# Two attention layers and a mixture of experts on one core: the low part of the query and key split moved within the causal unit

**Trace summary.** How to read it: one execution, slowest core, us unless ns; L and a number is a source line. 1 busy time by engine, 2 the same in 40 slices (tenths; PEclk the granted TensorE clock), 3 DMA queues, 4 the chain that set the end, 5 groups by cost and what they waited for, 6 DMA issues and landing times.

```text
span 739.5 us, 20439 instructions
## 1 busy us (share of the span) xinstructions
PE 620.1 (84%) x7679; PEld 380.0 (51%) x7679; DVE 564.7 (76%) x1265; ACT 463.2 (63%) x774; POOL 420.5 (57%) x646
## 2 busy tenths in 40 slices
PE   3568998989988879898988888898968999999960
PEld 1333444444544444344434444444423999999960
DVE  2565688788778898989898989888864678766665
ACT  3036676676676656676777776766776667655534
POOL 5026566677667452424655565566684765765663
PEclk9568999999999999999999999999997999999995
DMA  6746645645725517263544445351112133432665
GB/s 200 190 112 121 171 112 124 173 120 116 181 86 110 149 41 181 51 163 59 161 88 147 102 139 112 120 130 54 27 60 63 59 84 75 98 93 73 126 118 170
DMA packets 59004, 84.31 MB, mean 114 GB/s; under 512 B 7848, under 2 KB 48272, under 8 KB 55836
## 3 DMA queue, kind: packets, MB, share of 16 engines
q1 hardware_dynamic: 52284, 68.78, 36.9%
q0 software_dynamic: 6336, 13.71, 7.8%
q10 hardware_dynamic: 288, 0.52, 0.2%
HBM read 43.55 MB, written 37.17 MB: 109 GB/s over the span
## 4 chain that ended last, share of the span: by engine, by line
PE 50%; DVE 16%; ACT 10%; DMA 9%; issue 8%; POOL 4%; SPq 3%; POOLq 0%; ACTq 0%; DVEq 0%
PE side_ps L1502 10%; PE pair_ps L1651 8%; PE pair_ps L1663 8%; ACT probs L762 5%; DMA arena<-parts_dram 5%; PE pair_ps L1425 5%; DVE row_max L938 4%; PE pair_ps L1523 4%; PE side_ps L1562 2%; ACT parts L801 2%; DVE row_max L940 2%; PE pair_ps L1482 2%; DMA arena<-shift_t 2%; SPq L489 2%; POOL rows_dram L672 2%
## 5 line engine op out<-in xcount | busy, mean ns | idle before, releaser
L762 ACT ACTIVATE probs<-pair_ps 128x1024 f32<-128x1024 f32 x272 | 275.8, 1022 | 127.0 <-PE pair_ps L1425 125.3
L1502 PE MATMUL side_ps<-probs,v_aug 128*32 128x256 f32 (+3 forms) x2048 | 161.8, 411 | 9.1 <-POOL probs L660 4.0
L647 POOL TENSOR_SCALAR_AFFINE_SELECT probs<-probs 128x512 f32<-128x512 f32 x96 | 61.2, 637 | 113.1 <-ACT probs L762 112.1
L1425 PE MATMUL pair_ps<-arena 50*128 50x256 bf16 (+3 forms) x1024 | 107.7, 286 | 20.0 <-DMA arena<-shift_t 6.9
L889 ACT ACTIVATE arena<-pair_ps,arena 128x128 f32<-128x128 f32 x284 | 80.9, 368 | 56.3 <-PE pair_ps L1651 54.7
L929 DVE TENSOR_REDUCE row_max<-pair_ps 128x4 f32<-128x768 f32 x96 | 88.9, 950 | 28.5 <-PE pair_ps L1459 28.0
L713 POOL DMA_INDIRECT outputs_dram<-arena x71 | 71.8, 1011 | 44.6 <-DVE arena L1293 32.2
L938 DVE TENSOR_REDUCE row_max<-pair_ps 128x2 f32<-128x1024 f32 x64 | 76.8, 1219 | 9.3 <-PE pair_ps L1482 9.1
L1425 PEld LDWEIGHTS pair_ps<-arena 50*128 50x128 bf16 x1024 | 32.4, 95 | 99.6 <-issue 42.6
L1502 PEld LDWEIGHTS side_ps<-probs,v_aug 128*32 128x32 f32 x2048 | 48.1, 110 | 63.4 <-issue 37.4
L940 DVE TENSOR_REDUCE row_max<-pair_ps 128x8 f32<-128x1024 f32 x64 | 77.5, 1219 | 2.7 <-PE pair_ps L1482 2.7
(11 more groups left out here) (178 smaller groups left out, 1001.0 us busy)
## 6 DMA issues: line engine op xcount, KB each, us to landing
arena<-parts_dram SPq DMA_DIRECT2D x96, 192.0 KB
parts_dram<-parts SPq DMA_DIRECT2D x32, 384.0 KB
parts_dram<-parts SPq DMA_DIRECT2D x32, 256.0 KB
pack<-in_pack SPq DMA_DIRECT2D x8, 578.0 KB, 9.7
arena<-rows_dram SPq DMA_DIRECT2D x71, 65.0 KB, 1.9
parts_dram<-parts SPq DMA_DIRECT2D x32, 128.0 KB
arena<-parts_dram SPq DMA_DIRECT2D x32, 128.0 KB
resid<-outputs_dram POOLq DMA_DIRECT2D x6, 512.0 KB, 7.0
```

The lines of the kernel that those rows point to most:

```text
L762: nc.scalar.activation(probs[:, n % PROBS, :], pair_ps[RING_AT["score", n][0]][:, :, :].rearrange("p b t -> p (b t)"), ACT.Exp, scale=SCAL ...
L1425: last = nc.tensor.matmul(pair[:, r, col:col + width], k_st[u % STACKS][own, gs, j * P:(j + 1) * P], q_st[u % STACKS][own, gs, q0:q0 + wid ...
L1502: last = nc.tensor.matmul(o_ps[c * VHEAD:(c + 1) * VHEAD, q0:q0 + width], v_aug[u % 2][:, j, first:first + VHEAD], probs[:, slot, r * T + ...
```

**Timings so far.**

| quantity | before |
|---|---|
| median of 3 runs | 740.56 us |
| the profiled execution's own time, its span | 741.29 us, 739.5 us |
| PE (TensorE) busy | 620.1 us, 84% |
| DVE (VectorE) busy | 564.7 us, 76% |
| ACT (ScalarE) busy | 463.2 us, 63% |
| POOL (GpSimd) busy | 420.5 us, 57% |
| chain that ended last | PE 50%, DVE 16%, ACT 10%, DMA 9%, issue 8% |

**Reference program.**

```python
# x: (8, 512, 128), 16 heads of 8 channels
x = layernorm(x + local_attention(x))    # keys j with i - 128 <= j <= i
h = layernorm(x, ln1_g, ln1_b)
q, k, v = split(h @ w_qkv)
scores = where(causal, q @ k.T * 8 ** -0.5, min)
r = x + (softmax(scores) @ v) @ w_o
m = layernorm(r, ln2_g, ln2_b)
w, e = top_2(softmax(m @ w_gate))        # 8 experts, weights made to sum to 1
ffn = sum(w[e] * (gelu(m @ w1[e] + b1[e]) @ w2[e] + b2[e]))
out = layernorm(x + ffn + r)             # layernorm in float32
```

**Modification.** In causal iterations the call of `low_part` moves from step 2 to step 6 of VectorE's order, after the row maxima of that step. `low_at` keeps the old place for the start and for local iterations, so the low parts of units 10 to 15 move. The sync queue, the waits and all other engines' orders stay as they are.

```diff
 ADD_RESIDUAL = 14
+LOW_STEP = 6
...
+def low_at(it, k):
+
+    if it < 0 or layer(it) == LOCAL:
+        return project_at(it, k - 1)
+    return it + 2 if real(it + 2) and k == LOW_STEP else None
...
                     for u, m in MAXIMA.get((it, k), ()):
                         maximum(u, m)
-                    if project_at(it, k - 1) is not None:
-                        low_part(project_at(it, k - 1))
+                    if low_at(it, k) is not None:
+                        low_part(low_at(it, k))
                     if real(w) and k == MOMENTS[layer(w)]:
                         moments(w)
                         variances(w)
```

**Forecast.** The prediction took nearly full VectorE to bound the causal stage, with TensorE and ScalarE waiting on its row maxima; 1.62 us off less some 1.0 us paid again left about 0.6 us, six units 3.7 us: 736.9 us, range 731.5 to 741.5.

**Outcome.** Change in run time: +4.1%.

The changed kernel took 768.19 us (median of 10 runs, 764.19 to 772.58) against 738.86 us (10 runs of the kernel before, 733.87 to 742.17): ratio 1.0411, 95% interval 1.0371 to 1.0451. It is 29.3 us slower.

The account below looks back on a forecast made before the run.

Parts of the forecast that it names:

- the chain at step 2 gets shorter: VectorE, causal units: moving the low part's subtraction takes up to 1.10 + 0.52 = 1.62 us off the chain per unit.
- a gain of 0.6 us per unit: Causal units 10 to 15: about 0.6 us left of 1.62 us after some 1.0 us is paid again at step 6.
- The VectorE part of the sum: VectorE in six causal units: 1.62 us off at step 2, some 1.0 us paid again at step 6; 3.7 us gained.
- the stacks land "just in time": Sync queue's ten loads: start near 408, all over near 419, stacks somewhat earlier; TensorE's first row maxima need them at 419.26.
- Both terms of the landing: DMA: old transfers over soon after 414, plus 5 to 6 us of idle DMA, putting the end near 419.
- What a late landing costs: TensorE at step 15: stacks 2 us too late in each unit would lose 1.4 us in each of six units.
- The unfavourable case: Strongest way to the other side: stacks 2 us late, TensorE stands at step 15, six units lose 1.4 us each, 749 us.
- The range and the chances: Whole kernel: 731.5 to 741.5 us; 0.48 faster by over 0.5%, 0.37 within 0.5%, 0.15 slower by over 0.5%.
- A loss: Whole kernel slower by over 0.5%, given a chance of 0.15.

**Why the prediction was wrong.**

The main cause: the low part's subtraction releases ten loads of the query and key stacks, moving it by four steps moved them by 7.0 us, and they then landed after TensorE needed them. TensorE waited 17.2 us in six units, and with each wait its granted clock fell to half, for 6 to 10 us. With VectorE's order left as changed, and only the high part's loads issued ahead of the low part, the kernel took 738.36 us in place of 768.19 us; with VectorE's order of before and only the stores held back it took 778.96 us.

- **That the chain at step 2 gets shorter: right.** With the subtraction and a wait of 0.52 us taken off the chain at step 2, and most of it paid again at step 6, the prediction was left with a gain of 0.6 us per unit. Iteration 11 gained 0.43 us up to the point where TensorE is ready for the first row maxima (22.72 against 23.15 us). The kernel with the high part's loads put ahead shows 0.4 us in each of three units once its waits are taken off. The VectorE part of the sum had the right sign and was somewhat too large; it was the small part.
- **That the stacks land "just in time": the step that failed.** The prediction let the low part come 6.5 us later, took the transfers of the old trace to be over soon after 414 us, added 5 to 6 us of idle DMA, and so had all transfers over near 419 us on the clock of the old trace, the stacks somewhat earlier. The low part was 7.0 us later (10.04 against 3.05 us after the subtraction of the high part), and TensorE could go on 24.80 us after that subtraction, which is 420.9 us on that clock; it was ready for them after 22.72 us, at 418.8. The stacks were some two microseconds too late. Both terms of the landing were too small: before, the transfers ran on until 415, and after the change until about 440, which is 422.7 on the old clock, so that their end moved by 7.7 us and not by 5 to 6. The rows of windows, before and then after:

```profile
414.00:415.00 1.00, 0.56 (x14) 0.36 (x12) 1.00 (x2) 0.32 (x1) 0.89 (x2) 1.00 0.44 163
415.00:416.00 1.00, 0.65 (x12) 0.18 (x8) 1.00 (x2) 1.00 (x2) 0.00 (x0) 1.00 0.00 0
```

```profile
439.00:440.00 1.00, 1.00 (x8) 0.30 (x12) 0.97 (x1) 0.00 (x0) 0.00 (x0) 0.50 0.69 121
440.00:441.00 1.00, 1.00 (x13) 0.43 (x6) 0.25 (x1) 0.00 (x0) 0.00 (x0) 0.50 0.08 10
```

The idle stretch is there because the loads of the high part, although long ready, stand in the queue behind the stores of the low part: for six microseconds the engines moved 46 GB/s where they had moved 234 before. With those loads put ahead, TensorE waited 0.27 us in the same iteration in place of 2.08 us. The last 0.7 us of the 7.7 us are not taken apart by any run. A slack that is within two microseconds of nothing is not one to forecast a gain on; two of the prediction's own numbers (near 419 for the end, 419.26 for the need) said so.
- **What a late landing costs: mis-sized by a factor of four.** The unfavourable case was told with stacks 2 us late and 1.4 us lost per unit, 749 us in all. Stacks 2.08 us late cost 5.5 us in iteration 11: the wait in full, and 3.43 us more behind it, as TensorE ran at 1.2 GHz. In the windows the granted clock is 1.00 up to the wait, 0.74 in the two microseconds that hold the end of it and 0.50 for eight more. Sixteen matmuls of probabilities with values took 1.86 us there, and 1.00 us elsewhere in the same chain (start us, us, what):

```profile
438.98 1.86 PE side_ps L1510 x16
...
451.68 1.00 PE side_ps L1510 x16
```

The clock was in no term of the prediction. With 12 added matmuls inside the wait, and the stacks as late as before, the clock stayed at 1.00 in four of the six units, the stretches behind their waits were 2.3 to 3.4 us shorter, and the kernel took 757.2 us.
- The Trainium skill, "TensorE: Matmul & The Clock Gate", part 1 on the clock gate, says that TensorE's clock is halved to 1.2 GHz after idle time and given back after work. The traces here agree: the granted clock is 1.00 ahead of each of the six waits, 0.50 behind it, and 1.00 again after 6 to 10 us.
- **The range and the chances: too narrow and on the wrong side.** 768.19 us lies far above 741.5 us. A loss had 0.15, although the transfer's arrival was a coin toss by the prediction's own sum.

A smaller delay had its price from another place: with the low part at step 4 the kernel took 753.68 us without one wait for the stacks. VectorE waited 12.2 us in four units until a scatter of routed rows had landed, which was issued among the loads. With a second buffer for those rows the same step 4 took 735.1 us, 0.46% under the kernel before (ratio 0.992 to 0.9989, so hardly clear of noise), and that buffer alone in the kernel before gained nothing (737.83 us). The Trainium skill, "DMA: Bandwidth & Descriptors", section "Queues, rings and completion order", says that each DMA engine takes turns between the queues that have work; the last scatter, issued among the loads, took 10.05 us, which fits, but no run here separates the queues' shares.

**What to carry to other kernels.**

Before an instruction is moved off a full engine, list what its semaphore releases: here a subtraction of 1.2 us held back ten loads of which four did not need it. Work out when the last byte lands and when it is first read, and where the two are within a few microseconds of each other give the loss the larger chance; put transfers that are ready ahead of those that wait in the same queue. Price a wait of TensorE by the stretch behind it at the lower clock as well, and look for a second reader of the same DMA time before the delay is called free.

**What was not expected of the hardware.**

- TensorE's waits of 1.98 us and more for the stacks were followed by 0.50 of the granted clock, and those of 1.44, 1.06, 0.90 and 0.82 us, in the kernel with the added matmuls, by 1.00. With the low part at step 4 and two row buffers a wait of 1.74 us was followed by 0.50. In iteration 11 after the change the wait itself cost less (2.08 us) than the slow stretch behind it (3.43 us).
- Twelve matmuls of 512 columns, given in turn to the two halves of the array's rows, took 1.46 us where twelve in a row had been put at 2.6 us. That the halves work side by side would explain it; no run tests it.
- The scatters of routed rows that were awaited for 0.4 us in all after the change were awaited for 12.2 us with the low part at step 4, where the loads were issued 1.9 us sooner (10.35 against 12.28 us after the high part's subtraction in iteration 11): for this reader the earlier loads were the worse ones. The last scatter was issued at 13.2 us in both, so that by the rows some seven of the ten loads were issued ahead of it with the low part at step 4 and three with it at step 6. That this made the difference is an inference.
